# MoE with the weights held still and 256 tokens moving, the group share multiplied in by GpSimd

### What does this kernel compute?

```python
x = hidden_states.reshape(-1, H)                      # 1024 tokens, H = 256
scores = softmax(x @ gate_w.T)                        # 64 experts
topk_w, topk_idx = top_k(scores, 8)
w_e = zeros((N, E)).at[arange(N)[:, None], topk_idx].add(topk_w)
flat = w_e[:, inv_map]                                # N, 8 groups, 8
scalar = flat.sum(-1)                                 # the group share
soft = softmax(where(flat == 0, -1e9, flat), axis=-1)
xg = x[:, None, :] + einsum('ngi,ghi->ngh', soft, mask_up_w)
g = einsum('ngh,gih->ngi', xg, gate_proj_w)           # 8 groups x 176 = 1408 units
u = einsum('ngh,gih->ngi', xg, up_proj_w)
a = silu(g) * u
d = einsum('ngi,ghi->ngh', a, down_proj_w)
y = einsum('ng,ngh->nh', scalar, d)
```

### Which lines change?

A unit of two batches, 256 tokens, now moves past held pieces of 128 gate or up units, so gate and up come out with units on partitions and tokens along the row. That is the form that the down projection holds, so the activated rows are no longer turned. A chunk is two pieces of 128 units (one in the last chunk of a unit of tokens), six chunks to a unit, 24 in all, and gate, up, the two splits and the down products of a chunk are steps of their own. The group share now differs along the row, so it is turned, stored to DRAM, loaded back broadcast over partitions, and multiplied into the silu by GpSimd. The down products of two batches gather in one bank over six chunks. The convolution's folds become steps of their own, the use of banks is planned anew, and all numbers in `TIMES` are new (left out below, as are smaller edits that follow from these).

```diff
-PART_TILES = [range(0, 4), range(4, 8), range(8, 11)]
-NPART = len(PART_TILES)
+PAIRS = 6
+NCHUNK = RUNITS * PAIRS
+TOK = RQ * P
+MID = TILES // 2
+MW = GI + P
+NVAL = 3
...
+def tiles_of(n):
+
+    first = 2 * (n % PAIRS)
+    return range(first, min(first + 2, TILES))
+
+
+def cuts_of(n):
+
+    tiles = tiles_of(n)
+    units = [t * P for t in tiles]
+    inner = {(NI - u) % NI for u in units}
+    edges = sorted({0, P} | {c for c in inner if c < P})
+    return [(a, b, [(u + a) // NI for u in units]) for a, b in zip(edges, edges[1:])]
+
+
+def share_loads(n):
+
+    return sum(len(cuts_of(m)) for m in range(n % NVAL, n + 1, NVAL))
...
         return one_by_one((kind, "moe", r) if kind in ("stat", "norm") else (kind, r) for kind in (
-            "stat", "norm", "turn_x", "logits", "top", "turn_top", "flat", "soft", "turn_soft"))
+            "stat", "norm", "turn_x", "logits", "top", "turn_top", "flat", "turn_share", "soft", "turn_soft"))
...
-        "chunks": one_by_one(("chunk", b, c) for b in range(B) for c in range(NPART)),
-        "turns": one_by_one(("turn_a", b, c) for b in range(B) for c in range(NPART)),
-        "downs": one_by_one(("down", b) for b in range(B)),
+        "gates": one_by_one(("gate", n) for n in range(NCHUNK)),
+        "ups": one_by_one(("up", n) for n in range(NCHUNK)),
+        "highs": one_by_one(("act_hi", n) for n in range(NCHUNK)),
+        "act_lows": one_by_one(("act_lo", n) for n in range(NCHUNK)),
+        "downs": one_by_one(("down", n) for n in range(NCHUNK)),
...
+             "hidden": 1, "out": 1}
     by_batch = ("scores", "read", "out")
     for i, step in enumerate(SCHEDULE):
         kind = step[0]
         if kind in by_batch:
             reads[kind] = len(UNITS[step[1]])
-        if kind == "conv":
-            use(step, ([Y0, Y1, DN] if i < first_chunk else [Y0, Y1])[conv % (3 if i < first_chunk else 2)], 2)
+        if kind == "conv" and i < first_chunk:
+            use(step, [Y0, Y1, DN][conv % 3], 2)
             conv += 1
-        elif kind == "chunk":
-            k = (step[1] * NPART + step[2]) % 2
-            use(("gate",) + step[1:], [G0, G1][k], 1)
-            use(("up",) + step[1:], [U0, U1][k], len(cut(step[2], NI)))
-        elif kind == "turn_a":
-            use(step, TR, 2)
+        elif kind == "gate":
+            use(step, [G0, G1][step[1] % 2], 1)
+        elif kind == "up":
+            use(step, [U0, U1][step[1] % 2], 1)
         elif kind == "down":
-            use(step, DN, 2 if step[1] < B - 1 else 1)
...
+    ring_at = region(4 * 2 * 2 * 2 * TOK)
+    a_t = sb("a_t", [P, 2, 2, 2 * TOK], F32R, ring_at)
+    val_at = region(4 * NVAL * 2 * TOK)
+    val = sb("val", [P, NVAL, 2 * TOK], F32, val_at)
+    share_at = region(4 * NVAL * 2 * TOK)
...
@@ -535,10 +584,17 @@
             half, p = divmod(k, Q // RQ)
             wait_drained(eng, ("turn_att", half, p))
         elif which == "cross":
-            for b in batches_of(which, k):
-                wait_drained(eng, ("down", b))
+            wait_drained(eng, ("sum", batches_of(which, k)[-1] // RQ))
...
+            def load_share(n):
+                if n % PAIRS == 0:
+                    sp.wait_ge(share_stored, 16 * (n // PAIRS + 1))
+                if n == 0:
+                    wait_filled(sp, ("turn_down", 5))
+                if n >= NVAL:
+                    sp.wait_ge(shared, n - NVAL + 1)
+                for p0, p1, groups in cuts_of(n):
+                    step = (groups[-1] - groups[0]) * TOK
+                    src = bass.AP(share_rows.tensor, (n // PAIRS * NG + groups[0]) * TOK,
+                                  [[0, p1 - p0], [step, len(groups)], [1, TOK]])
+                    sp.dma_start(share[p0:p1, n % NVAL, 0:len(groups), :], src).then_inc(share_loaded[n % NVAL], 16)
...
+                if kind == "turn_share":
+                    r = step[1]
+                    wait_drained(sp, step)
+                    sp.dma_start(share_rows[r], share_t[:, :]).then_inc(share_stored, 16)
+                    ready = (r + 1) * PAIRS
+                    for n in range(loads, min(ready, shares_wanted(step))):
+                        load_share(n)
+                    loads = max(loads, min(ready, shares_wanted(step)))
+                elif kind == "gate":
+                    for n in range(loads, min(ready, shares_wanted(step))):
+                        load_share(n)
+                    loads = max(loads, min(ready, shares_wanted(step)))
...
+                elif kind == "turn_share":
+                    r = step[1]
+                    wait_drained(pe, ("flat", r), 1)
+                    turn(step, [(scal[:, b, :], P, NG) for b in batches_of("moe", r)])
...
-                elif kind == "chunk":
-                    _, b, c = step
-                    half, q = b // Q, b % Q
-                    if b == 0 and c == 0:
-                        for which in WORDS:
-                            for k in range(NCH):
-                                wait_drained(pe, ("mask_lo", which, k))
-                    claim(pe, ("up", b, c))
-                    claim(pe, ("gate", b, c))
-                    if b % RQ == 0 and c == 0:
-                        wait_drained(pe, ("turn_soft", b // RQ))
-                    rows = slice(q * P, (q + 1) * P)
-                    cols = columns_of_part(c)
-                    w_cols = cols.stop - cols.start
-                    ops = [(xt[half][:, kt, pa, rows], kt, pb) for kt in range(2) for pa, pb in ((0, 0), (0, 1), (1, 0))]
-                    for i, (lhs, kt, part) in enumerate(ops):
-                        for w, name in enumerate(("gate", "up")):
-                            pe.matmul(psum((name, b, c))[:, 0:w_cols], lhs, w_split[:, w, kt, part, cols],
-                                      start=i == 0, stop=False)
-                    for w, name in enumerate(("gate", "up")):
-                        for gh, whole, here in cut(c, GI // 2):
-                            last = pe.matmul(psum((name, b, c))[:, here], soft_t[half][:, gh, rows], m_stack[:, w, whole],
-                                             start=False, stop=here.stop == w_cols)
-                        fill(last, (name, b, c))
-                elif kind == "turn_a":
-                    _, b, c = step
-                    wait_drained(pe, ("up", b, c))
-                    turn(step, [(act[:, r * P:(r + 1) * P], P, P) for r in PART_TILES[c]])
+                elif kind in ("gate", "up"):
+                    n = step[1]
+                    half, cols = columns_of(n // PAIRS)
+                    if n == 0:
+                        for k in range(NCH):
+                            wait_drained(pe, ("mask_lo", kind, k))
+                        pe.wait_ge(m_cleared, 1)
+                    if n % PAIRS == 0:
+                        wait_drained(pe, ("turn_x", n // PAIRS))
+                        wait_drained(pe, ("turn_soft", n // PAIRS))
+                    claim(pe, step)
+                    w = WORDS[kind]
+                    tiles = tiles_of(n)
+                    for i, t in enumerate(tiles):
+                        dst = psum(step)[:, i * TOK:(i + 1) * TOK]
+                        for kt in range(2):
+                            for pa, pb in ((0, 0), (0, 1), (1, 0)):
+                                pe.matmul(dst, w_split[:, w, kt, pb, t * P:(t + 1) * P], xt[half][:, kt, pa, cols],
+                                          start=i + kt + pa + pb == 0, stop=False)
+                        for gh in range(2):
+                            if t != MID and gh != (t > MID):
+                                continue
+                            last = pe.matmul(dst, m_stack[:, w, (t + gh) * P:(t + gh + 1) * P], soft_t[half][:, gh, cols],
+                                             start=False, stop=t == tiles[-1] and (t != MID or gh == 1))
+                    fill(last, step)
                 elif kind == "down":
-                    b = step[1]
-                    if b == 0:
+                    n = step[1]
+                    r, s = divmod(n, PAIRS)
+                    if n == 0:
                         for p in range(6):
                             wait_drained(pe, ("turn_down", p))
-                    claim(pe, step)
-                    for r in range(TILES):
-                        for c in range(NPART):
-                            if r == PART_TILES[c].start:
-                                wait_drained(pe, ("turn_a", b, c))
-                        if b == B - 1:
-                            last = split_product(psum(step)[:, 0:L], lambda part: a_t[:, r, part, :],
-                                                 lambda part: d_split[:, r, part, :], r == 0, r == TILES - 1)
-                            continue
-                        both = d_split[:, r, :, :].rearrange("p a c -> p (a c)")
-                        if r == 0:
-                            pe.matmul(psum(step)[:, 0:2 * L], a_t[:, r, 0, :], both, start=True, stop=False)
```

(219 more changed lines are left out.)

51 lines of the change are left out of this document (29 added, 22 removed), and 50 rows, old and new, of the table TIMES.

### What does the profiler show before the change?

The page is one execution under the profiler, slowest core; times in us unless marked ns, Lnnn a source line. Parts: engine busy times, 40 slices in busy tenths (PEclk is TensorE's granted clock), DMA queues, the critical chain, the costliest instruction groups (busy, mean ns, idle before and its releaser), DMA issues.

```text
span 227.7 us, 4257 instructions
## 1 busy us (share of the span) xinstructions
PE 218.1 (96%) x1419; PEld 199.1 (87%) x1419; DVE 177.5 (78%) x507; ACT 112.2 (49%) x221; POOL 77.2 (34%) x113
## 2 busy tenths in 40 slices
PE   7997999989999999999999999999999999999895
PEld 7887999977889889889889889889899989999784
DVE  4579899988988989888877796973488547876774
ACT  2412667933254433745444473485652494347342
POOL 2589887476284221010041353100102210401420
PEclk9999999999999999999999999999999999999999
DMA  6499890000000007000000000000000000000011
GB/s 179 141 330 282 254 353 24 3 0 3 0 1 3 0 3 224 6 1 3 0 0 0 3 0 1 4 0 0 0 0 22 27 0 3 0 24 27 0 48 49
DMA packets 14069, 11.48 MB, mean 50 GB/s; under 512 B 2944, under 2 KB 13792, under 8 KB 14048
## 3 DMA queue, kind: packets, MB, share of 16 engines
q1 hardware_dynamic: 11792, 11.03, 15.9%
q10 hardware_dynamic: 2256, 0.18, 0.9%
HBM read 10.14 MB, written 1.07 MB: 49 GB/s over the span
## 4 chain that ended last, share of the span: by engine, by line
PE 74%; DVE 8%; DMA 6%; SPq 4%; issue 4%; POOL 2%; ACT 1%; ACTq 0%; DVEq 0%; POOLq 0%
PE bank L817 27%; PE bank L655 10%; PE bank L847 7%; PE bank L821 5%; PE bank L898 4%; PE bank L882 4%; PE bank L845 4%; DMA inv_i<-in_inv_map 3%; SPq L614 2%; PE bank L648 2%; PE bank L856 2%; PE bank L868 1%; DVE w_split L1110 1%; PE bank L702 1%; DMA lags<-in_kernel_rev 1%
## 5 line engine op out<-in xcount | busy, mean ns | idle before, releaser
L817 PE MATMUL bank<-w_split,xt 128*128 128x512 f32 (+1 forms) x288 | 66.5, 379 | 0.1
L817 PEld LDWEIGHTS bank<-w_split,xt 128*128 128x128 f32 x288 | 51.3, 188 | 7.2 <-issue 0.3
L1363 DVE SCALAR_TENSOR_TENSOR act<-silu,scal,bank 128x176 f32<-128x176 f32 (+2 forms) x80 | 23.8, 356 | 17.0 <-ACT silu L1054 16.9
L1054 ACT ACTIVATE silu<-bank 128x512 f32<-128x512 f32 (+1 forms) x24 | 13.5, 562 | 28.3 <-PE bank L821 28.2
L1524 POOL TENSOR_TENSOR fold<-prod 128x512 f32<-128x512 f32 x16 | 20.7, 1292 | 16.3 <-DVE att L1222 14.8
L847 PE MATMUL bank<-d_split,a_t 128*128 128x512 f32 x70 | 25.0, 397 | 0.0
L907 ACT ACTIVATE a_t<-bank 128x512 fp32r<-128x512 f32 (+1 forms) x24 | 13.4, 560 | 21.1 <-PE bank L655 20.7
L571 POOL TENSOR_TENSOR kv<-ctx_ext 128x640 f32<-128x640 f32 x15 | 19.5, 1318 | 4.3 <-ACT ctx_ext L907 2.3
L845 PE MATMUL bank<-d_split,a_t 128*128 128x256 f32 x77 | 20.5, 281 | 0.0
L1465 POOL TENSOR_SCALAR ve<-mv 128x2 f32<-128x2 f32 (+2 forms) x11 | 3.1, 285 | 47.1 <-DVE mv L1145 47.1
L1110 DVE TENSOR_TENSOR a_t<-bank,a_t 128x512 fp32r<-128x512 f32 (+1 forms) x24 | 15.4, 640 | 1.6 <-ACT a_t L907 1.6
(11 more groups left out here) (170 smaller groups left out, 478.2 us busy)
## 6 DMA issues: line engine op xcount, KB each, us to landing
toe<-lag_rows SPq DMA_DIRECT2D x3, 512.0 KB, 9.2
ring<-in_down_p SPq DMA_DIRECT2D x2, 704.0 KB, 7.8
ctx<-in_ctx_rows SPq DMA_DIRECT2D x2, 512.0 KB, 5.8
ring<-in_gate_p SPq DMA_DIRECT2D x2, 512.0 KB, 6.8
ring<-in_up_p SPq DMA_DIRECT2D x2, 512.0 KB, 6.4
out_x<-x_res SPq DMA_DIRECT2D x3, 256.0 KB, 2.1
tern_w<-in_w_fc SPq DMA_DIRECT2D x1, 640.0 KB, 4.8
tern_w<-in_w_proj SPq DMA_DIRECT2D x1, 640.0 KB, 6.7
```

Of the source, the lines that this page charges most:

```text
L817: pe.matmul(psum((name, b, c))[:, 0:w_cols], lhs, w_split[:, w, kt, part, cols], start=i == 0, stop=False)
L1054: drain(act_e.activation(silu[:, n % 2, 0:w_cols], psum(("gate", b, c))[:, 0:w_cols], ACT.Silu), ("gate", b, c))
L1363: drain(dve.scalar_tensor_tensor(out=act[:, whole], in0=silu[:, n % 2, here], scalar=scal[:, b, g:g + 1], in1=psum(("up", b, c))[:, here], ...
```

### How fast was the old version?

| what | before |
|---|---|
| median time | 229.38 us |
| span of the profiled execution | 227.7 us, 4257 instructions |
| TensorE busy | 218.1 us (96%), 1419 matmuls |
| TensorE weight loads | 199.1 us (87%) |
| VectorE busy | 177.5 us (78%) |
| ScalarE busy | 112.2 us (49%) |
| GpSimd busy | 77.2 us (34%) |
| TensorE's share of the chain that ended last | 74% |

### What happened to the run time?

Run time went down by 0.96%.

The changed kernel takes 227.5 us (median of four runs, 226.66 to 227.57) against 229.32 us; the ratio is 0.9904, 95% interval 0.9876 to 0.9932. It is faster by 1.8 us, where 226.0 us was predicted. One of the four executions ran at a granted TensorE clock of 1.00 throughout and took 226.66 us; the other three had a mean of 0.992 and took 227.44 to 227.57 us. The profile is of one of these three.

What follows compares the result with a forecast made beforehand. TensorE was taken to bound the MoE: 112 us of its work becomes 107 plus 1, about 4.5 us saved with shorter matmuls counted, less 1 to 1.5 us at the end. Forecast 226.0 us, range 221.0 to 231.0.

Steps and rivals of the forecast that it cites:

- TensorE bounds the MoE: MoE stretch: TensorE is busy in all 30 us of a 30 us window, VectorE 20, GpSimd under 3.
- TensorE saves about 4.5 us: MoE matmuls: 112 us before, 107 us plus 1 us for turning the shares after; a saving of about 4.5 us.
- the turns at 10 us: MoE on TensorE: turns of activated rows go, saving 10 us; shorter matmuls give half of that back.
- A 256-column matmul with weights of its own: MoE on TensorE: after the change, such matmuls follow each other at a pitch of 0.12 us.
- GpSimd's 24 products are off the path: MoE on GpSimd: 24 products at 1292 ns, 31 us in all, off the path while two chunks are in flight.
- The rival by which the longer chain through GpSimd and the loads would leave TensorE idle in every chunk: MoE: TensorE idle about 0.4 us in each of 24 chunks, 10 us, giving 235 us; chance of slower 0.25.
- At the end 1 to 1.5 us come back: Behind the last down projection: units 3 and 4 become ready together, later; 1 to 1.5 us of the saving lost.
- The 3.7 us of idle time that the prediction read in the last 16 us: End of the kernel before: the last 16 us already have 3.7 us of TensorE idle.

### Why was the prediction right in its main sum and short in the rest?

The main cause of the 1.8 us: TensorE's work in the MoE fell by 4.9 us, and 2.7 us of that was lost again ahead of the first MoE chunk, where in the new order two GpSimd products held up VectorE and TensorE's clock dropped. With these two products moved ahead and a gap in TensorE's work filled by dead matmuls, the changed kernel took 224.77 us, 4.5 to 4.7 us under the kernel before (229.32 us beside the changed kernel, 229.49 beside that run).

**"TensorE bounds the MoE": right.** Between the first gate product and the last down projection TensorE was busy for 149.91 of 149.92 us before and 137.44 of 137.60 after. When dead work equal to the removed turns was put back, the kernel took 235.28 us, 8.6 us more than the changed kernel at the same full clock (226.66 us), for turns that had held TensorE for 8.9 us. TensorE was busy in all 146.58 us of that kernel's MoE.

**"TensorE saves about 4.5 us": right, 4.9.** The forecast took the turns at 10 us and gave half of that back. Measured from start to start, the turns were worth 8.9, and 4.0 came back: the turns of the share cost 0.8 and the shorter matmuls 3.2. Both terms were taken about 1 us too large, and that these errors nearly cancel is luck. A 256-column matmul with weights of its own started every 0.120 to 0.123 us, as forecast, while two of them do the work of one 512-column matmul at 0.229 (twelve in 2.75 us).

**"GpSimd's 24 products are off the path": nearly right in the MoE.** With them left out the kernel was 0.3 to 0.9 us faster at equal clock, for 30 us of GpSimd work, and the MoE stretch went from 137.60 to 136.90 us. The rival by which the longer chain through GpSimd and the loads would leave TensorE idle in every chunk, for 235 us, needed 10 us of idle time; there was 0.16.

**"At the end 1 to 1.5 us come back": wrong.** Units 3 and 4 of the second layer, the last two batches, do become ready together, and the stretch behind the last down projection did grow, from 18.30 to 22.74 us. But TensorE's work in it grew more, from 13.99 to 19.21 us, so idle time fell from 4.31 to 3.53. The prediction took it that a later start means more waiting. That the two units, side by side with the rest of the unit before them, fill each other's gaps is a reading of the trace that no run tested. The 3.7 us of idle time that the prediction read in the last 16 us also counts 0.3 us behind the end of the span (227.7 us).

**What the sum left out: the stretch ahead of the MoE.** The prediction gave it no term, because its work is hardly changed; its order is. TensorE's idle time there rose from 5.32 to 7.47 us, and its clock fell once. Two causes were measured one by one. Two key-value products of GpSimd came to stand beside VectorE's normalisation, whose four pieces took 3.24 instead of 1.38 us with TensorE waiting 1.6 us behind them; with just these two products moved ahead the kernel took 225.65 us, 1.85 less. And the granted clock was 0.86 between 50 and 60 us and 0.96 in the next ten; with a 1.2 us wait there, for the first router's chosen experts, filled by dead matmuls it stayed at 1.00, and the kernel took 226.68 us, 0.8 less. So 2.7 us ahead of the MoE weren't charged, and 1 to 1.5 us were charged to the end that didn't come; it is luck that the second error made up for about half of the first, and the difference is most of the 1.5 us by which the time was missed. The sum of 4.9 us saved and 2.7 us lost gives a gain of 2.2 us against the measured 1.8; the 0.4 us between them were not traced further.

What stays open: why the clock drops in some executions of one kernel and not in others (in three of four of the changed kernel, in one of four with GpSimd's new products left out); and what the old order ahead of the first chunk would do as a whole. With it grafted onto the changed kernel the time was 232.77 us, but there the graft itself made TensorE wait 4.5 us for the second router's rows; whether a better joined one would do more than the two moved products isn't known.

### What carries over to other kernels?

Turning a product round so that its output is already in the next product's form saved the matmuls it removes here because TensorE was full there (137.44 of 137.60 us), and the narrower matmuls took part of it back; count both in pitches, from start to start (0.121 us for the new gate and up matmuls), not in mean durations (0.284). A change that comes with a new order has to be read in every stretch, also where its own work isn't: here more than half of the gain was lost ahead of the changed part. When a VectorE operation takes far more than its usual time, as 3.24 us here instead of 1.38, look at what GpSimd does in the same microseconds before looking at VectorE.

### What did the runs show of the hardware?

VectorE's `TENSOR_SCALAR` from SBUF to SBUF was held up by a GpSimd `TENSOR_TENSOR` beside it. Four such pieces of the normalisation (line 1276) stood beside two key-value products, which took 2.51 us together: the first two pieces took 1.34 us each, about as long as one product, the two behind the products 0.72 us together, and all four 3.24 us. In the kernel before none of its ten pieces took over 416 ns. The Trainium skill, "SBUF — State Buffer", section "SBUF: two separate sides", says that some of VectorE's operations take a pair of SBUF ports that GpSimd also uses, under an exclusive lock held for the whole instruction, so that the loser blocks; this trace agrees, with 3.24 us against 1.38. VectorE's `BATCH_NORM_STATS2` beside the same GpSimd products, in the kernel that moved them, wasn't stretched. Its timeline:

```profile
37.71 1.40 DVE L1236 BATCH_NORM_STATS2 stats<-x_res 128x6 f32<-128x256 f32 x4
```

In the kernel without that overlap the same four took 1.40 us too. So these products cost nothing beside one kind of VectorE work and 1.9 us beside another.

TensorE's clock fell once in the profiled execution of the changed kernel, to the lower of its two levels, 1.2 instead of 2.4 GHz, for 3.4 us:

```profile
57.29:60.70 3.41, 3.41 (x16) 3.09 (x15) 3.25 (x10) 0.46 (x2) 0.00 (x0) 0.50 0.00 0
```

TensorE was busy in all of it, so about 1.7 us of work at full clock were lost. Ahead of it TensorE had waited 1.6 us at 42.6, 1.2 us at 54.9 and 0.5 us at 56.5. With the first wait gone the clock still fell in every one of four executions; with the second filled and the first left it fell in none of four, and with both done in none of four. Of the executions of the changed kernel itself three had the fall and one didn't, 0.8 to 0.9 us apart: about half of the lost work was on the path.
